# Row statistics on ScalarE, centring one step later and new edges in a cross-attention and quantised feed-forward kernel

**Profile.** The page is one execution under the profiler, slowest core; times in us unless marked ns, Lnnn a source line. Parts: engine busy times, 40 slices in busy tenths (PEclk is TensorE's granted clock), DMA queues, the critical chain, the costliest instruction groups (busy, mean ns, idle before and its releaser), DMA issues.

```text
span 1152.8 us, 29319 instructions
## 1 busy us (share of the span) xinstructions
PE 987.6 (86%) x9649; PEld 642.4 (56%) x9649; DVE 1076.7 (93%) x1711; ACT 822.4 (71%) x2091; POOL 714.7 (62%) x930
## 2 busy tenths in 40 slices
PE   5999899899999999999998766877777777777775
PEld 3666566566666666666666433544444444444444
DVE  2699999999999999999999899999999999999996
ACT  3656566566666666666654477999999999999993
POOL 4355555666555565655556446777777777777776
PEclk8999999999999999999999888999999999999998
DMA  4567756776666787677875301333333333333324
GB/s 137 147 135 171 177 128 155 152 154 140 150 151 151 149 153 151 150 150 151 156 143 110 97 19 28 38 37 36 36 36 36 36 36 36 37 36 37 35 36 68
DMA packets 145430, 114.71 MB, mean 100 GB/s; under 512 B 52536, under 2 KB 135864, under 8 KB 145360
## 3 DMA queue, kind: packets, MB, share of 16 engines
q1 hardware_dynamic: 127776, 96.90, 38.4%
q0 software_dynamic: 16864, 16.26, 12.0%
q10 hardware_dynamic: 720, 0.66, 0.2%
HBM read 71.75 MB, written 33.63 MB: 91 GB/s over the span
## 4 chain that ended last, share of the span: by engine, by line
DVE 53%; issue 25%; PE 18%; DVEq 1%; ACT 1%; POOL 1%; DMA 1%; POOLq 0%; ACTq 0%
DVE nm_part L689 10%; DVE gn_low L809 7%; DVE gn_high L809 7%; PE banks L1318 5%; DVE h L704 3%; DVE inv_sum L738 3%; PE banks L1327 3%; DVE o_t L782 3%; DVE gn_low L795 2%; DVE q_t L773 2%; DVE h L761 2%; DVE h_max L719 2%; DVE gn_high L795 2%; DVE f_st L743 2%; PE banks L1302 2%
## 5 line engine op out<-in xcount | busy, mean ns | idle before, releaser
L991 ACT ACTIVATE probs<-banks 120x512 f32<-120x512 f32 x256 | 137.7, 590 | 115.7 <-PE banks L1259 115.7
L689 DVE TRANSPOSE_TENSOR_REDUCE nm_part<-banks 128x64 f16<-128x2048 f32 x64 | 147.5, 2305 | 4.1 <-PE banks L1247 4.0
L1029 ACT ACTIVATE g_dev<-g,g_sum 128x1024 bf16<-128x1024 f32 x128 | 149.1, 1165 | 0.0
L1034 ACT ACTIVATE g<-banks,h_dq 128x1024 f32<-128x1024 f32 x128 | 142.5, 1130 | 7.8 <-PE banks L1192 7.8
L1327 PE MATMUL banks<-wo_sb,o_t 128*128 128x256 f32 x512 | 140.3, 399 | 1.0 <-DVE o_t L843 1.0
L1210 PE MATMUL banks<-w_t,g_t 128*128 128x256 bf16 x1008 | 125.4, 279 | 14.3 <-ACT g_t L1067 11.8
L1186 PE MATMUL banks<-w_t,h_t 128*128 128x512 bf16 x512 | 127.5, 394 | 2.0 <-ACT g L1034 1.3
L1210 PEld LDWEIGHTS banks<-w_t,g_t 128*128 128x128 f16 x1008 | 95.9, 100 | 54.0 <-issue 27.3
L1318 PE MATMUL banks<-xt,wq_c 128*128 128x256 f32 x512 | 123.9, 386 | 0.0
L541 POOL TENSOR_TENSOR f_r<-f_ve,neg_half 128x2 f32<-128x2 f32 x62 | 49.4, 796 | 101.2 <-DVE f_ve L765 101.2
L497 POOL TENSOR_TENSOR xr<-xr,bo_bc 128x512 f32<-128x512 f32 x64 | 81.8, 1278 | 45.9 <-DMA xr<-in_x 45.6
(11 more groups left out here) (167 smaller groups left out, 2673.8 us busy)
## 6 DMA issues: line engine op xcount, KB each, us to landing
x_in<-in_x SPq DMA_DIRECT2D x64, 256.0 KB, 4.4
xt<-in_x_t SPq DMA_DIRECT2D x64, 256.0 KB, 4.1
xr<-in_x SPq DMA_DIRECT2D x64, 256.0 KB, 5.5
out<-xr SPq DMA_DIRECT2D x64, 256.0 KB, 5.9
out<-res POOLq DMA_DIRECT2D x62, 256.0 KB, 4.4
ctx_t<-in_ctx_t SPq DMA_DIRECT2D x64, 128.0 KB, 4.0
r_bc<-r_rows SPq DMA_DIRECT2D x64, 128.0 KB, 4.8
w_raw<-in_w_t SPq DMA_DIRECT2D x8, 256.0 KB, 4.9
```

What stands on the lines that cost most here:

```text
L689: dve.tensor_reduce(nm_part[:, :, 0:C * RB], blocks_p, AX.X, ALU.max, negate=True, apply_transpose=True).then_inc(max_done, 1)
L991: act.activation(probs[:, p, j, :, :], sc_p[0:KV, j, :, :], ACT.Exp, scale=SCALE).then_inc(probs_done, 1)
L1029: act.activation(g_dev[:, t, :], g[:, p, t, :], ACT.Square, scale=-float(F), bias=g_sum[:, p, t:t + 1], accum_out=g_ssq[:, p, t:t + 1]).th ...
L1034: act.activation(g[:, p, t, :], u_p[t], ACT.Gelu, scale=h_dq[:, b, t:t + 1], accum_out=g_sum[:, p, t:t + 1]).then_inc(gelu_done, 1)
```

**Starting point.**

| what | value |
|---|---|
| median of the timed runs | 1159.16 us |
| profiled execution, its own time | 1154.52 us |
| its span, first to last instruction | 1152.8 us |
| busy: PE, DVE, ACT, POOL | 987.6, 1076.7, 822.4, 714.7 us |
| granted TensorE clock, mean | 0.978 |
| HBM traffic over the span | 91 GB/s |

**Computes.**

```python
# x: (64, 256, 256), ctx: (64, 120, 192); hd = 32, 8 heads; _layernorm has no gain and no bias
def xattn(q, kv, Wq, Wk, Wv, Wo, bo):
    qh, kh, vh = heads(q @ Wq), heads(kv @ Wk), heads(kv @ Wv)
    attn = softmax(einsum('bqhd,bkhd->bhqk', qh, kh) * hd ** -0.5)
    return einsum('bhqk,bkhd->bqhd', attn, vh).reshape(B, Lq, 256) @ Wo + bo

def ffn(x, g1, b1n, w1, b1, g2, b2n, w2, b2):
    h = bitlinear(layernorm(x, g1, b1n), w1, b1)        # 256 -> 1024
    h = layernorm(gelu(h), g2, b2n)
    return bitlinear(h, w2, b2)                         # 1024 -> 256
# bitlinear: each row of x is rounded to 8 bits by its own largest magnitude,
#            w to -1, 0, 1 by its mean magnitude
x = x + xattn(_layernorm(x), ctx, ...)                  # this sum is called x1
x = x + ffn(_layernorm(x), ...)                         # two layernorms in a row
```

**Change tried.** On VectorE, `bn_stats`, `bn_aggr` and `f_ve` leave the attention step. ScalarE gets `row_statistics`: per tile one copy with a sum (the mean) and one square with a sum, for block `i-2`, behind the exponentials. GpSimd makes the variance term and the power from it (`scale_rows`), at the head of its step. Centring of x1 now handles block `i-3`, right ahead of the affine. The inverse of the sums (`inv_sum`) stands directly behind the scores' maxima. The transposed maxima move from PSUM bank 0 to bank 3, so that `first_values` now waits for their reader, and `turn_minima` for `q_done` and `v_done`. GpSimd adds the biases at the tail of its step, SyncE issues `out<-xr` and `r_bc` ahead of the other loads, and ScalarE's cast moves ahead of the sums over x; its four exponentials run in one piece. At the edges, the first feed-forward matmuls (`first_rows_up`) go into step 63, the weights' sum into step 62, a scaling goes from VectorE to ScalarE, and the hand-written hand-over is in a new order.

```diff
@@ SyncE, attn: behind turn_rows
+                    b, r = i - 4, n
+                    if live(b, NB):
+                        sp.wait_ge(b2_done, b + 1)
+                        sp.dma_start(out[b].rearrange("(t p) n -> p t n", p=P), xr[:, r, :, :]).then_inc(x1_stored[r], 16)
+                    b = i + 2
+                    if live(b, NB):
+                        after(sp, q_done, b - 1)
+                        sp.wait_ge(r_stored[p], (b - p) * 8 + 16)
+                        sp.dma_start(r_bc[:, p, :], r_rows[b].rearrange("(a n) -> a n", a=1).to_broadcast([P, ROWS])).then_inc(r_loaded[p], 16)
...
-                        after(sp, h_centred, b - 5)
+                        after(sp, h_centred, b - 6)
...
@@ GpSimd
+                def scale_rows(b, m):
+                    after(pool, h_affine, b - 1)
+                    pool.wait_ge(x1_ssq, b * T + T)
+                    pool.tensor_tensor(f_ve[:, m, :], f_ssq[:, m, :], var_mul[:, :], ALU.mult).then_inc(f_ve_done, 1)
+                    pool.wait_ge(f_ve_done, 2 * b + 1)
+                    pool.tensor_tensor(f_ve[:, m, :], f_ve[:, m, :], var_add[:, :], ALU.add).then_inc(f_ve_done, 1)
+                    pool.wait_ge(f_ve_done, 2 * b + 2)
+                    pool.tensor_tensor(f_r[:, m, :], f_ve[:, m, :], neg_half[:, 0:T], ALU.pow).then_inc(f_r_done, 1)
...
@@ VectorE, attn: gone from the step
-                            last = dve.bn_stats(f_st[:, p, t, :], xr[:, r2, t, :])
-                        last.then_inc(x1_stats, 1)
...
-                            last = dve.bn_aggr(f_mv[:, p, t, :], f_st[:, p, t, :])
-                        last.then_inc(x1_aggr, 1)
...
-                                dve.tensor_scalar(f_ve[:, p, :], f_mv[:, p, :, 1], 1.0 + LN_EPS, LN_EPS * LN_EPS,
-                                                  ALU.mult, ALU.add).then_inc(f_ve_done, 1)
...
@@ VectorE, hand-over
+                dve.wait_ge(x1_ssq, (NB - 2) * T)
+                centre_h(NB - 3, 1, [f_mean[:, 1, t:t + 1] for t in range(T)])
                 affine_h(NB - 3, 1)
                 invert(NB - 1, 3)
+                add_y(NB - 2, 2)
                 split(NB - 1, 3)
+                statistics(NB - 2, 2)
+                centre_h(NB - 2, 2, [f_mv[:, 0, t, 0:1] for t in range(T)])
                 dve.wait_ge(gains_loaded, 32)
                 centre(0, 0)
-                add_y(NB - 2, 2)
                 weigh(NB - 1, 3)
-                statistics(NB - 2, 2)
-                centre_h(NB - 2, 2)
...
@@ ScalarE
+                def row_statistics(b, p, r):
+                    after(act, f_ve_done, 2 * b - 2)
+                    after(act, h_centred, b - 1)
+                    act.wait_ge(x1_done, b + 1)
+                    for t in range(T):
+                        act.activation(x1_sq[:, p, t, :], xr[:, r, t, :], ACT.Copy, scale=1.0 / D,
+                                       accum_out=f_mean[:, p, t:t + 1]).then_inc(x1_summed, 1)
+                    for t in range(T):
+                        act.wait_ge(x1_summed, b * T + t + 1)
+                        act.activation(x1_sq[:, p, t, :], xr[:, r, t, :], ACT.Square, scale=-1.0,
+                                       bias=f_mean[:, p, t:t + 1], accum_out=f_ssq[:, p, t:t + 1]).then_inc(x1_ssq, 1)
...
@@ TensorE
-        nmt_p = bank[0][:, P:P + P // 2].bitcast(F16)
+        nmt_p = bank[3][:, 0:P // 2].bitcast(F16)
...
                 def turn_minima(b):
+                    pe.wait_ge(q_done, left(b + 2))
+                    pe.wait_ge(v_done, left(b + 2))
...
                 def first_values(b, p):
                     after(pe, q_done, b)
                     after(pe, v_done, b)
+                    after(pe, min_done, b - 1)
...
+                    if isinstance(i, int) and i == NB - 1:
+                        pe.wait_ge(bias_load, 16 * HC)
+                        pe.wait_ge(bt_done, 2)
+                        pe.wait_ge(turned[0], 16)
+                        pe.wait_ge(probs_done, 4 * i + 2)
+                        first_rows_up(0)
```

More of the change, by code:

```diff
@@ L517, in attn @@
                     if live(b, NB):
-                        pool.wait_ge(raw_ps, i + 1)
-                        add_b2(b, (n + 1) % 4)
-                    b = i - 1
-                    if live(b, NB):
-                        add_bo(b, (n + 3) % 4)
+                        scale_rows(b, q)
                     b = i + 3
@@ L698, in attn @@
                         largest(i)
-                    b = i - 3
+                    b = i - 1
                     if live(b, NB):
-                        dve.wait_ge(f_r_done, b + 1)
-                        dve.wait_ge(h_centred, b + 1)
-                        for t in range(T):
-                            last = dve.scalar_tensor_tensor(out=h[:, r1, t, :], in0=h[:, r1, t, :],
-                                                            scalar=f_r[:, q, t:t + 1], in1=b1n_bc[:, :],
-                                                            op0=ALU.mult, op1=ALU.add)
-                        last.then_inc(h_affine, 1)
+                        after(dve, split_done, b - 1)
+                        dve.wait_ge(sum_ps, b + 1)
+                        dve.reciprocal(inv_sum[:, q, :], sum_p).then_inc(inv_done, 1)
                     b = i
@@ L902, in _ @@
                 statistics(NB - 1, 3)
-                centre_h(NB - 1, 3)
+                centre_h(NB - 1, 3, [f_mv[:, 1, t, 0:1] for t in range(T)])
                 ffn(2, 2)
@@ L1022, in attn @@
                     if live(i, NB):
-                        exponentials(i, p, range(HC // 2, HC))
-                    if live(i - 4, NB):
-                        cast_rows(i - 4, n % 4)
+                        exponentials(i, p, range(HC))
+                    if live(i - 2, NB):
+                        row_statistics(i - 2, p, (n + 2) % 4)
                 def deviation(b, t, p):
@@ L1194, in rows_up, with first_rows_up @@
                     last.then_inc(u_ps, T)
+                def first_rows_up(t):
+                    for m in range(F // 512):
+                        cols = slice(m * 512, (m + 1) * 512)
+                        for c in range(C):
+                            pe.matmul(u_p[t][:, cols], h_t[:, 0, t * C + c, :], w1_t[:, c, cols],
+                                      start=(c == 0), stop=False, skip_group_check=True)
+                    for m in range(F // 512):
+                        cols = slice(m * 512, (m + 1) * 512)
+                        last = pe.matmul(u_p[t][:, cols], bias_st[32 * t:32 * t + NBIAS, 0, :],
+                                         bias_mov[32 * t:32 * t + NBIAS, cols], start=False, stop=True, skip_group_check=True)
+                    last.then_inc(u_ps, 1)
                 def turn_bias(b):
```

160 lines of the change are left out of this document (84 added, 76 removed).

**Effect.** Faster: a run takes 3.3% less time than it did.

The changed kernel takes 1119.77 us (median of 9 runs, 1116.59 to 1127.8) against 1158.88 us for the kernel before on the same chip: a ratio of 0.9669, 95% interval 0.9643 to 0.9695. The forecast was 1116, with a range of 1104 to 1146. Its profiled execution took 1119.67 us, with a span of 1118.0; before it was 1154.52 and 1152.8. So by the traces 34.8 us went, by the medians 39.1: the profiled execution of before lay 4.6 us under its median, that of after does not.

What follows compares the result with a forecast made beforehand. VectorE bounds the attention step, then TensorE. Written-out steps 20.0, loop 13.1, last five 6.2 and hand-over 4 sum to 43.3 us; from the median 1159.16 that gives 1116 us, range 1104 to 1146.

Steps and rivals of the forecast that it cites:

- The bound: Attention loop: VectorE sets the 9.585 us step; its chain falls to 8.7 us, so the bound passes to TensorE.
- The signs: Changed loop: steps 9.06 to 9.2 us, VectorE idle ahead of q_t and maxima, pairs 0.87, adds ending before nm_t.
- Loop: The 30 attention loop steps: 9.15 us each instead of 9.585, giving 13.1 us.
- the first rival: Attention steps: late r_bc for q_t or another wait holds loop steps at 9.585 us; total 1148 us, chance 0.12.
- Written-out steps: The 26 written-out attention steps: 9.28 us each, 0.3 of it asides that stay, giving 20.0 us.
- my step on holds: GpSimd's bias adds behind quantising end before centring: the affine pair's 0.98 us hold goes, with 2.3 us to spare.
- Last five: The last five attention steps: 9.28 us each instead of 10.52, giving 6.2 us.
- Hand-over: Last scores to first feed-forward centring: less idle time and no held affine pair, between 0 and 7.1 us, taken as 4.
- The start: Start of the kernel: left as it is, no gain or loss, since no steady row there is edited.
- The rule against it: Trainium skill: VectorE instructions with two SBUF inputs wait for GpSimd's SBUF reads; nm_t would have ended 0.5 us later.
- half-way: Attention steps: VectorE and TensorE wait in turn, 9.35 us a loop step, 9.65 otherwise; total 1133 us, chance 0.20.
- slower: Attention steps: GpSimd's small instructions hold VectorE (1179 us, chance 0.05), or bias adds reach centring and affine (1215, chance 0.03).

Runs made afterwards that it cites:

- run 2: Changed kernel with bn_stats and bn_aggr issued by VectorE again where they stood, results unused: 1174.9 us, ratio 1.0133 to the kernel before.
- run 3: Changed kernel with one of the two halves of each query's sum left out on TensorE: 1114.15 us, ratio 0.9612 to the kernel before.
- run 9: Changed kernel with the query-scale chain a step earlier and SyncE issuing x_in and r_bc first: 1114.58 us, ratio 0.963 to the kernel before.
- run 10: Changed kernel with edits of start, hand-over, GpSimd's asides and early query scales together: 1106.44 us, ratio 0.9559 to the kernel before.
- run 1: Kernel before, old order, with only bn_stats and bn_aggr of the attention steps left out: 1148.6 us, ratio 0.9918 to the kernel before.
- run 8: Changed kernel with bias splitting moved to GpSimd ahead of quantising, and weight rounding and clamping behind the bias adds: 1116.03 us, ratio 0.9642.
- run 4: Changed kernel with GpSimd's two bias adds ahead of the quantising instead of behind it: 1219.9 us, ratio 1.0527 to the kernel before.

**Why the prediction was right, and where not.**

*The bound.* Right: TensorE followed VectorE's 9.585 us, and the bound passed to TensorE. VectorE's chain was put at 8.33 + 0.4 = 8.7; runs 2 and 3 have 8.75. TensorE's mean step of 9.06 is what run 9 shows over the loop, but it is no floor: run 10 has 9.02. The 0.32 us of a loop turn was read as a fixed cost of the sequencer, and it shrank to 0.02 to 0.05 us; why, no run shows.

*The signs.* The transpose does start later behind the maxima (0.39), the pairs take 0.88 and the adds end before `nm_t`, as forecast. I also wrote that VectorE would stand idle ahead of `q_t` and the maxima, and that it is wrong if VectorE still has no idle time in the loop. That sign failed: a usual step has no bracket at either place. Length less busy time is 0.64 us a step, but it is 0.60 in run 2, where VectorE has no room at all. The 0.26 us of room lies in gaps of a tenth, like the 0.1 us between `nm_t`'s end and x1, which starts at 405.89, and only runs that add and remove work tell it from none. Of the other two signs of being wrong, `q_t` did wait for r_bc, in 6 of 30 steps, and ScalarE made TensorE late in one, the step of 10.39.

*What the gain is made of.* The sum takes VectorE's step down by the work removed, 1.25 us, to where TensorE takes over. The square of run 2 shows that this holds only with the new order: the same work removed in the old one gives 10 us. The prediction named the order's parts (the hold, ScalarE, the reciprocal), but priced them at nothing or at 0.5 a step at most. Written that way, it would have forecast about the same for run 1, which takes 29 us more than the changed kernel.

*Extra semaphores on TensorE, 0.09 a step.* At most 0.03, the steps of 9.01 against 8.98; no run takes the waits out alone.

*ScalarE.* Priced at nothing, and rightly: it is busy 227.68 / 30 = 7.6 us of a step, 7.8 forecast, and its exponentials still have idle time ahead of them, 19.7 us over the loop.

*Loop, -13.1 forecast, -11.4 measured.* What failed is the first rival, late rows for `q_t`: I gave it all steps or none. It happened in single steps, and run 9 gives 4.5 us back. The late row was not r_bc alone but x_in too, which I had not reckoned.

*Written-out steps, 9.28 forecast, 9.36 measured.* Asides left at 0.3 a step, between 0 and 0.47; it was 0.35 over 9.01. Much of it is not asides by their own length but holds by GpSimd's adds and weight operations, which my step on holds had declared gone: it looked at the adds and the affine alone. Run 8 gets 5.2 us of some 9 back by moving them, and the four slowest steps that stay wait for r_bc.

*Last five, -6.2 and -7.1.* The mean of 9.11 hides two errors: the first four take 9.43, longer than the 9.28 forecast, and the fifth, in which there are no queries left to make, 7.81 instead of 10.43. I had given it the same 9.28.

*Hand-over, -4 forecast, -1.4 measured.* The failed term. The hold of 2.0 us went, and a wait of 3.60 us for GpSimd's power came, since the statistics of block 61 now stand in GpSimd's row behind the adds. To the first centring, which I had put at some 15 us, it is 20.82 us, longer than the 19.61 of before; from there to the first feed-forward affine it is 3.01 us instead of 5.53, which makes the sum -1.4. I wrote that a stall goes and did not ask what is late next.

*The start, "left as it is".* The second failed term, 3.0 us between the two traces, put at nothing because no steady row was edited: nmt_p's new bank gives the first transpose a wait (1.81 us), and the loads of wo and bo now stand ahead of the first r_bc (issued at 14.78 us instead of 13.08). The diff showed both.

*The slack in the total.* The terms were 8.5 us too good against the profiled execution (43.3 against 34.8). The total is off by 4 only, because I subtracted them from a median 4.6 us above that execution: that half of the error cancelled is luck. 1111 was the forecast for the trace, which took 1119.67.

*The rule against it.* It has two halves. Beside long GpSimd instructions VectorE waits as the rule says: run 4's pair ends at 415.25 us, 0.3 behind the second add, and a 128x8 subtraction of VectorE, shown with run 8, ends at 121.51, 0.02 behind its add. A short one did not hold it: a power on 128x2 numbers from 404.92 to 405.62 left `nm_t` its 0.43 from 405.36, as in the earlier trace rows; there the measurement decides against the rule. What of VectorE is held and what is not shows at the hand-over of the changed kernel:

```profile
626.63 0.69 DVE L878 TENSOR_REDUCE h_max<-h 128x2 f32<-128x512 f32 x1
627.42 0.55 DVE L882 TENSOR_SCALAR h_cl<-h_max 128x2 f32<-128x2 f32 x1
...
626.68 1.27 POOL L507 TENSOR_TENSOR xr<-xr,bo_bc 128x512 f32<-128x512 f32 x1 [1.00 <-DVE h L873]
```

Beside the same add `h_max` takes its 0.69 us, and `h_cl`, one input and all, 0.55 instead of 0.17. The Trainium skill (SBUF — State Buffer, section Who interferes with whom) states that a tensor_reduce never contends on this chip, and that a tensor_scalar can, in its two-port modes. The trace agrees with both.

*The rivals.* No shorter step (1148), half-way (1133) and slower (1179, 1215) did not come. The one of 1215 was put at 10.7 a step; run 4, which makes it happen, has 10.94.

**What to carry to other kernels.**

When two engines are nearly as full as each other (here within 3%), taking work off the one that sets the step can give little by itself, here 10 of 39 us: ask of each instruction in the shorter chain what now stands in the hole. Measure the room by adding and by removing work, because the timeline shows it as gaps too small to read. And for each thing that a change moves, a PSUM bank and a row of the transfer list included, look at its first and its last use, not at the steady step alone.
